# Cross-attention of a decoder on eight cores: value and output weights folded per head, probabilities normalised before they are turned, wide query weights folded into the keys

## The edit

Per head, the masked values times the output weights are made from the context alone (`VW`, 5 chunks of 128 rows per half of the heads), so that weighing gives the output itself; the output's turning, `Vb`, the spreading constants and their load go. The sums (DVE) and the division move ahead of the turning, the division to POOL for all units but the last. In the wide stage the query weights are multiplied into the masked keys as well, so that the scores come from `xnT` directly; its context work, up to the folded keys and the masked values, is done in the favor stage. That stage also makes its values without a turning and `proj` in one DVE instruction.

```diff
+class Context:
+    def mask_values(self, dve, half, bank):
+        if self.wide:
+            ...
+            for j in range(4):
+                ins = dve.tensor_tensor(self.VM[:, half, STRIP[j]:STRIP[j] + 2 * SC]..., bank(half)[:, j * SC:(j + 1) * SC]..., ..., ALU.mult)
+        else:
+            dve.scalar_tensor_tensor(self.VM[:, half, 0:HALF * SC]..., bank(0)[:, 0:SC]..., self.piece("bv"), ..., ALU.add, ALU.mult)
+    def fold_keys(self, pe, i, bank, KM):
+        ...
+        for j in range(3 * i, min(3 * i + 3, self.nj)):
+            ins = pe.matmul(bank(i)[:, j % 3 * 2 * SC:(j % 3 + 1) * 2 * SC], self.w[:, c + j * P:c + (j + 1) * P],
+                            KM[:, 2 * j:2 * j + 2, :].rearrange("p a s -> p (a s)"), start=True, stop=True)
+    def fold_values(self, pe, i, bank):
+        ...
+        for x in range(4 * i, min(4 * i + 4, 2 * NCHUNK)):
+            half, part = divmod(x, NCHUNK)
+            ...   # wide: one or two matmuls
+            ins = pe.matmul(out, self.VM[:, half, P * part:P * (part + 1)], self.w[:, c:c + P], start=True, stop=True)
 def cross_attention(core, index, pieces, rows, dh, x):
+        def normalise(engine, u, done):
+            engine.tensor_tensor(by_head(u), by_head(u), rden[:, u, :].unsqueeze(2).to_broadcast([P, HU, SC]), ALU.mult)
             @block.gpsimd
+                for u in range(NU - 1):
+                    pool.wait_ge(summed, u + 1)
+                    normalise(pool, u, normed)
+                    if u >= LAG_ADD - 2 and u % 2 and ahead.next is not None:
+                        ahead.power(pool, (u - LAG_ADD + 2) // 2)
             @block.tensor
-                    turn_o: pe.transpose(turned_o, both, ident); out: pe.matmul(result, OT[...], weight("wo", j), ...)
+                def turn(u):
+                    pe.wait_ge(normed, u + 1)          # the last unit: last_normed
+                    ...
+                def weigh(u):
+                    for c in range(NCHUNK):
+                        ins = pe.matmul(out, PTs[:, u % 3, c, :], context.VW[:, half, c, :], start=(half == 0 and c == 0), stop=False)
+                for r in range(NU + LAG_WEIGH):
+                    if r < NU:
+                        scores(r)
+                    if r == 1:
+                        for i in range(3):
+                            context.fold_values(pe, i, bank_vw)
+                    if 0 <= r - LAG_WEIGH:
+                        weigh(r - LAG_WEIGH)
+                    if 0 <= r - LAG_TURN < NU:
+                        turn(r - LAG_TURN)
             @block.scalar
+                    for g in range(2 if u < NU - 1 else 1):      # both parts of PTs kept by ACT
             @block.vector
+                for r in range(NU + LAG_ADD - 1):
+                    if r >= LAG_ADD and (r - LAG_ADD) % 2 == 0:
+                        residual((r - LAG_ADD) // 2)
+                    if r < NU:
+                        maxima(r)
+                    if 1 <= r <= NU:
+                        sums(r - 1)                          # reduce over pr, reciprocal
+                    if r == NU:
+                        normalise(dve, NU - 1, last_normed)
+                    if r < NU:
+                        shift(r)
 def favor_attention(core, index):
-                for h in range(NH):
-                    pool.tensor_scalar(proj[:, h, :], st.piece("proj"), core.const("head8")[:, h:h + 1], 0.0, ALU.mult, ALU.add)
+                context.clear(pool)
             @block.tensor
-                    ins = pe.transpose(ps_t[:, t * P:(t + 1) * P], O[:, t, :], ident)
+                    ins = pe.matmul(ps_k[:, 0, t * P:(t + 1) * P], xnT[:, t * P:(t + 1) * P], st.piece("wv"), start=True, stop=True)
+                context.keys(pe, context_k); context.values(pe, context_v)       # 8 matmuls each
+                context.fold_keys(pe, i, context_f, KM)                          # 8 matmuls in 3 groups
             @block.vector
+                dve.tensor_tensor(proj[:], st.piece("proj")..., core.const("head8")..., ALU.mult)
+                context.mask_keys(dve, t, context_k, KM); context.mask_values(dve, half, context_v)
 def build(nc, ins, out):
-                sp.dma_start(core.spread_all[:], ins["spread"]).then_inc(loaded, 16)
```

More of the change, by code:

```diff
@@ L84 @@
 HALF = NH // 2
-NSPREAD = -(-HALF * SC // P)
-SPREAD, NALLSPREAD = columns(("rows", NSPREAD * P), ("heads", NSPREAD * HALF))
+NCHUNK = 5
+STRIP, STRIPS = (0, 256, 486, 718), 896
 class Core:
@@ L222, in power, with gpsimd @@
                                ALU.pow).then_inc(self.rstd_ready, 1)
-    def gpsimd(self, pool):
+    def gpsimd(self, pool, done=0):
         if self.next is None:
             return
-        for n in range(len(self.order)):
+        for n in range(done, len(self.order)):
             self.power(pool, n)
@@ L850, in cross_attention @@
     nc = core.nc
-    NJ = NH * dh // P
     scale = float(dh) ** -0.5
     wide = dh == 64
-    G, HU = 4, NH // 2
+    G, HU = 4, HALF
     nt = x.shape[1]
     NU = 2 * nt
[L857 to L886, removed]
+    LAG_TURN, LAG_WEIGH, LAG_ADD = 2, 3, 5
+    PARTS = (range(0, 3), range(3, NCHUNK))
     with ExitStack() as ctx:
@@ L890, in cross_attention @@
         ahead = Ahead(st)
+        context = Context(st, index)
         xnT = core.xnT
[L892 to L896, removed]
+        QT = None if wide else st.sb("QT", [P, nt * P])
         sc = st.sb("sc", [P, 2, HU, SC])
-        pr = st.sb("pr", [P, 3, NCH * CW])
-        PTs = st.sb("PTs", [CW, 3, NCH, P])
+        pr = st.sb("pr", [P, 3, NCHUNK * P])
@@ L908, in cross_attention @@
[L908 to L913, removed]
@@ L932, in keep_query_v @@
[L932 to L947, removed]
+        padded, q_made, q_kept = (st.sem(n) for n in ("padded", "q_made", "q_kept"))
@@ L949, in bank_s @@
+        scored, topped, shifted, exped, summed, normed, last_normed = (st.sem(n) for n in (
+            "scored", "topped", "shifted", "exped", "summed", "normed", "last_normed"))
+        turned, kept, last_kept, weighed, out_made, added = (st.sem(n) for n in (
+            "turned", "kept", "last_kept", "weighed", "out_made", "added"))
+        ident = core.const("ident")
         def bank_s(u):
             return ps_s[:, 2 * (u % 2):2 * (u % 2) + 2, 0:G * SC].rearrange("p g (h s) -> p g h s", h=G)
[L953 to L957, removed]
@@ L959, in next_bank, with bank_k, bank_v, bank_vw @@
         def next_bank(t):
             return ps_s[:, t, 0:P]
-        def bank_q(j):
-            return ps_s[:, (j + (0 if wide else 2)) % 4, 0:nt * P]
-        def probabilities(u):
+        def bank_k(n):
+            return ps_t[:, 0, :]
+        def bank_v(n):
+            return ps_t[:, 1, :]
+        def bank_vw(i):
+            return (ps_o[:, 0, :], ps_o[:, 1, :], ps_t[:, 0, :])[i]
+        def by_head(u):
             return pr[:, u % 3, 0:HU * SC].rearrange("p (h s) -> p h s", h=HU)
-        def outputs(u):
-            return ps_o[:, u % 2, 0:HU * dv].rearrange("p (h d) -> p h d", h=HU)
+        def normalise(engine, u, done):
+            engine.tensor_tensor(by_head(u), by_head(u), rden[:, u, :].unsqueeze(2).to_broadcast([P, HU, SC]),
+                                 ALU.mult).then_inc(done, 1)
@@ L984, in _ @@
                 st.arrive(pe)
[L986 to L1006, removed]
-                if not wide:
[L1009 to L1013, removed]
@@ new lines, in scores @@
+                def scores(u):
+                    t, half = divmod(u, 2)
+                    if not wide and u < 2:
+                        pe.wait_ge(q_kept, 1)
+                        pe.wait_ge(context.k_masked, u + 1)
+                    if u >= 2:
+                        pe.wait_ge(shifted, u - 1)
+                    for g in range(2):
+                        h0 = half * HU + g * G
+                        ins = pe.matmul(ps_s[:, 2 * (u % 2) + g, 0:G * SC], (xnT if wide else QT)[:, t * P:(t + 1) * P],
+                                        context.K[:, h0:h0 + G, :].rearrange("p h s -> p (h s)"), start=True, stop=True)
+                    ins.then_inc(scored, 1)
@@ new lines, in turn @@
+                def turn(u):
+                    if u < NU - 1:
+                        pe.wait_ge(normed, u + 1)
+                    else:
+                        pe.wait_ge(last_normed, 1)
+                    if u == 0:
+                        pe.wait_ge(padded, 1)
+                        pe.wait_ge(context.v_kept, 3)
+                    for g in range(2):
+                        if u >= 1:
+                            pe.wait_ge(kept, 2 * (u - 1) + g + 1)
+                        for n, c in enumerate(PARTS[g]):
+                            ins = pe.transpose(ps_t[:, g, n * P:(n + 1) * P], pr[:, u % 3, c * P:(c + 1) * P], ident)
+                        ins.then_inc(turned, 1)
@@ new lines, in weigh @@
+                def weigh(u):
+                    t, half = divmod(u, 2)
+                    if u < NU - 1:
```

(156 more changed lines are left out.)

321 lines of the change are left out of this document (139 added, 182 removed).

## The program it belongs to

```python
q, k, v = heads(xn @ Wq + bq), heads(ctx @ Wk + bk), heads(ctx @ Wv + bv)   # wide: no biases
attn = softmax(q @ k.T / sqrt(dh))              # 16 heads x 512 x 77
y = concat(attn @ v) @ Wo + bo                  # wide: y * tanh(gate)
```

## Baseline

| | |
|---|---|
| median of 3 runs (range) | 1055.18 us (1055.09 to 1058.34) |
| profiled execution: time; span of its slowest core | 1055.07 us; 1053.3 us |
| busy PE / DVE / ACT / POOL | 81% / 66% / 39% / 29% of the span |
| stage 1 (narrow), first work to next stage's | 93.3 to 134.5 us |
| stage 3 (favor) | 183.6 to 229.2 us |
| stage 4 (wide) | 229.2 to 299.0 us |
| stage 7 (narrow) | 810.0 to 850.0 us |
| stage 10 (narrow, 4 units) | 996.7 to 1021.0 us |

### Its profile

One profiled execution on the slowest core, in us unless ns is written; L12 is line 12 of the kernel. 1 busy time (PEld: TensorE's weight loads), 2 busy tenths in 40 slices (PEclk: granted clock), 3 DMA queues, 4 the chain that ended last, 5 costly groups with the idle time before them and its releaser, 6 DMA issues. The chain is left out here.

```text
span 1053.3 us, 15694 instructions; the slowest of 8 cores (1049.5 to 1053.3 us)
## 1 busy us (share of the span) xinstructions
PE 857.8 (81%) x4936; PEld 673.3 (64%) x4936; DVE 698.2 (66%) x2526; ACT 413.3 (39%) x997; POOL 307.8 (29%) x512
## 2 busy tenths in 40 slices
PE   6898897879989887778586785867898889899887
PEld 3565766447869765556475574756776758666567
DVE  4655645547631259999999999999991721454255
ACT  3552342313244355444343343334332344453333
POOL 1000031310021215354635455546571011210013
PEclk9897989869989899989899797989568979879889
DMA  4003000222030000000000000000001220000030
GB/s 116 1 1 120 2 22 1 81 70 91 1 115 1 11 1 1 1 1 1 1 1 1 0 2 1 1 1 2 2 1 61 104 90 1 11 1 1 26 110 7
DMA packets 2820, 27.95 MB, mean 27 GB/s; under 512 B 561, under 2 KB 817, under 8 KB 1714
## 3 DMA queue, kind: packets, MB, share of 16 engines
q1 hardware_dynamic: 2738, 26.94, 7.4%
HBM read 26.81 MB, written 0.13 MB: 26 GB/s over the span
## 5 line engine op out<-in xcount | busy, mean ns | idle before, releaser
L2434 DVE MAX8 top<-arena_even 128x8 f32<-128x192 f32 (+30 forms) x473 | 163.2, 386 | 0.0
L2439 DVE MATCH_REPLACE8 arena_even<-top,arena_even 128x264 f32<-128x264 f32 (+46 forms) x409 | 153.3, 382 | 0.0
L221 POOL TENSOR_TENSOR ln_rstd<-ln_var,consts 128x1 f32<-128x1 f32 x44 | 25.0, 568 | 389.0 <-DVE ln_var L191 386.9
L2327 ACT ACTIVATE arena_odd<-Dk,nb 128x264 f32<-128x264 f32 (+31 forms) x64 | 36.1, 564 | 145.5 <-POOL Dk L2122 145.3
L2207 PE MATMUL ps_c<-post_over,arena_odd 128*128 128x128 f32 (+1 forms) x384 | 71.4, 321 | 16.4 <-ACT AT L2347 9.3
L1524 DVE SCALAR_TENSOR_TENSOR X<-ps_y,cw,X 128x128 f32<-128x128 f32 x90 | 25.7, 345 | 82.4 <-PE ps_y L1354 82.4
L2186 PE MATMUL ps_m<-arena_even 128*128 128x264 f32 (+55 forms) x112 | 47.4, 510 | 40.2 <-ACT arena_even L2301 40.2
L2207 PEld LDWEIGHTS ps_c<-post_over,arena_odd 128*128 128x128 f32 (+1 forms) x384 | 55.0, 208 | 26.4 <-issue 12.9
L2035 PE MATMUL ps_c<-QB,KT 128*128 128x128 f32 (+1 forms) x336 | 51.5, 317 | 22.9 <-ACT AT L2347 22.1
L2120 POOL TENSOR_SCALAR Dk<-Dt,kth 128x520 f32<-128x520 f32 (+24 forms) x25 | 49.4, 1976 | 70.5 <-DVE kth L2450 70.5
L2035 PEld LDWEIGHTS ps_c<-QB,KT 128*128 128x128 f32 (+1 forms) x336 | 47.6, 220 | 23.6 <-issue 23.5
(11 more groups left out here) (421 smaller groups left out, 2140.2 us busy)
## 6 DMA issues: line engine op xcount, KB each, us to landing
arena_even<-w_dram SPq DMA_DIRECT2D x1, 4180.0 KB, 16.0
arena_odd<-w_dram SPq DMA_DIRECT2D x1, 4100.0 KB, 15.4
arena_odd<-w_dram SPq DMA_DIRECT2D x1, 3460.0 KB, 13.5
arena_even<-w_dram SPq DMA_DIRECT2D x1, 3076.0 KB, 12.6
arena_even<-w_dram SPq DMA_DIRECT2D x1, 2944.0 KB, 12.0
arena_odd<-w_dram SPq DMA_DIRECT2D x1, 2306.0 KB, 10.3
arena_even<-w_dram SPq DMA_DIRECT2D x1, 2057.5 KB, 9.5
arena_even<-w_dram SPq DMA_DIRECT2D x1, 1024.0 KB, 10.2
```

What stands on the lines that cost most here:

```text
L2327: act.activation(A[:, g % 4, 0:w], Dk[:, g % 3, 0:w], ACT.Exp, bias=nb[:, g % 4:g % 4 + 1], scale=scale, accum_out=den[:, g % 4:g % 4 + 1] ...
L2434: dve.max(eight(g, r, half), source(g, r, half)).then_inc(step[g % 2], 1)
L2439: dve.match_replace(source(g, 1, half), eight(g, r, half), source(g, r, half), -BIG).then_inc(step[g % 2], 1)
```

## On the chip

Change in run time: -0.17%.

The changed kernel takes 1053.52 us (median of 20 runs) against 1055.35 us for the kernel before (20 runs beside it): ratio 0.9983, 95% interval 0.9976 to 0.9991. The forecast of 1016 us was wrong: 1.8 us came where 39 were expected.

What follows compares the result with a forecast made beforehand. The prediction took the wide stage to hold the time, its units bound by VectorE and a slightly longer ring through GpSimd. Savings of 33 (wide) + 6 (narrow) + 1 (first load) - 1 (favor) = 39 us gave 1016 us, between 1003 and 1028.

Steps and rivals of the forecast that it cites:

- the units get no shorter, the tail does: Narrow stages: unit length unchanged, the tail's end moves from 132.9 to about 130 us.
- turning and the next scores wait behind it on TensorE, so I take 2.85 us a unit: Wide stage: GpSimd's multiplication of 1.5 to 2.4 us, with turning and scores queued behind it, sets 2.85 us a unit.
- the sum: Whole kernel: forecast savings of 33 + 6 + 1 - 1 = 39 us.
- The wide stage, forecast at 33 us less: Wide stage: work ends near 264 us instead of 297.2 us, 33 us saved.
- The first maximum: Wide stage: the first maximum starts near 230.4 us instead of 245.81, as keys, values and query tiles leave the stage.
- From it to the end of the last shift, forecast at 25.5 us: Wide stage: eight units with two residuals between them take about 25.5 us, to 256 us.
- the tail from there to the last normalised tile, forecast at 7.5 us: Wide stage: exponential, sum, division, turning, weighing, residual and normalisation take about 7.5 us, ending near 264 us.
- The narrow stages, forecast at 3 us less in each of the two of eight units and nearly nothing in the short one: Stages 1 and 7: 3 us saved in each by an earlier first maximum and shorter tail; stage 10: nearly nothing.
- The favor stage and the first load: Favor stage gains some 3 us, gives them back, perhaps 1 more, for 24 context matmuls; the lost first load saves 1.
- The way to a slower kernel that was named: GpSimd well over 4 us a multiplication: 28 units at 4.5 us give back 46 us, about 1062 us; chance of slower 0.03.

## Afterwards

### Why the prediction was wrong

- **Main cause of the outcome: the order in ScalarE's queue.** The change's new loop takes the exponential of unit r first and copies out the turned probabilities of unit r-2 after it; the old loop had the copies first. Weighing, turning and the next scores stand behind those copies in TensorE's queue, so the scores of a unit waited for the exponential of a unit two earlier. Swapping the two back in the changed kernel, with nothing added or removed, took it to 1025.7 us beside 1065.75 us for the kernel before (0.962, against 0.998 for the change as it was); swapping them in the narrow stages alone gave 0.967 and left the wide stage as long as it was; doing the swap the other way round in the old kernel made that 2.6% slower (interval 1.5 to 3.8%).
- **The step that failed** was "the units get no shorter, the tail does": it took a unit of a narrow stage as unchanged by the new loop. In the first narrow stage (core 3, the seven steps from the first shift to the last) a unit went from 2.56 to 3.74 us, which is 8.3 of the 9.3 us that this stage lost. In the wide stage the same omission sits in "turning and the next scores wait behind it on TensorE, so I take 2.85 us a unit": it followed the ring through GpSimd and left out the one through ScalarE. In the steady part of the narrow stage that ring was 6.87 us for two units, while VectorE had about 2.5 us of work in each besides the residual.
- **A second effect came with it and was not in the sum at all: the clock.** The stalls left TensorE idle for up to 2.3 us at a time; the granted clock of a narrow stage was 0.74, against 0.87 before, and ten weighing matmuls took up to 2.5 us instead of 1.38. Idle matmuls in those gaps, with the order kept, gave 1.5% back (ratio 0.983 to the kernel before), and the first narrow stage went from 50.4 to 46.3 us, nearly all of it behind the last shift. Of the 10.2 us that the order costs there (50.4 to 40.2 us), 3 to 6 remain at a high clock: with idle matmuls in both, the swap took the stage from 46.3 to 43.1 us, and against the swap without them it is 46.3 to 40.2. The rest is the low clock. The two are not cleanly apart, since the idle matmuls take time themselves.
- **The wide stage, forecast at 33 us less**, gave 25.4 us on core 3: 69.8 to 44.4 us. The first maximum came after 2.5 us instead of 16.6, where 1.2 had been forecast. From it to the end of the last shift, forecast at 25.5 us, it took 28.1; the tail from there to the last normalised tile, forecast at 7.5 us, took 12.2 and is the largest miss of the three. With the copies first these are 24.5 and 9.0 us and the stage takes 37.5 us, 32.3 less: close to the forecast, though the tail is 1.5 us above its term even then.
- **The narrow stages, forecast at 3 us less in each of the two of eight units and nearly nothing in the short one**, took 9.3, 9.2 and (of four units) 5.6 us more on core 3: that is 30 of the 37 us missing. With the three of them put back as they were and the wide one changed, the ratio to the kernel before is 0.976 (0.973 to 0.980). With the copies first they take 40.2 and 38.9 us against 41.1: 1 to 2 us less, and the short one, with the stage behind it, still 2 us more. Even so the units of the first one are longer than before, 3.06 us against 2.56 (3.5 us in all), and the shorter tail, 11.5 us against 15.0, only makes up for that: the first two steps, 1.54 us each in the old kernel, are 2.87 and 4.15 us, now that a sum stands in each round and the folding of the values ahead of the third scores. So the step missed apart from the order, too.
- **The favor stage and the first load**, forecast at 1 us lost and 1 gained: 1.5 us lost, and the first stage starts 2.1 us earlier on core 3. It is not a gain that lasts there, since that stage takes 82.8 to 85.3 us, by core, in both kernels (on core 3 82.8 before and 85.3 after).
- **The way to a slower kernel that was named**, GpSimd above 4 us a multiplication, did not happen: 1.22 us in all 24. The page "GPSIMD Engine Reference" of the Trainium skill (section 3.1, Elementwise) has GpSimd 1.96 times as long as VectorE for an add of two inputs of 2048 elements; here, for a multiplication of 616, it is 1216 to 799 ns, 1.52 times, and the measurement decides.

With the order of the copies put right, the ratio of 0.962 is 1016 us on the scale of 1055.35, just the total forecast. Part of that agreement is luck. On core 3, 5.6 us of the 40 gained came from three stages that the change does not touch (49.0 to 47.3, 67.4 to 66.8 and 78.2 to 74.9 us), where nothing was forecast, and the three narrow stages gave 1 us together where 6 were forecast. As written, the kernel could not reach it, since its loop order was overlooked.

### What to carry to other kernels

When a software-pipelined loop is rewritten, write down for each engine which operation of which unit stands first in a round, and follow the ring through every in-order queue, not only through the operations that are new; an engine that is 39% busy can set the pace by order alone. Where a producer's result for an older unit and work for a newer one meet in one queue, the older one goes first, if the others wait for it. Here a stall of TensorE was paid twice, in the wait and in the lower clock after it, so a small change of order moved the time by several per cent. Matmuls that do nothing, put into the gaps, brought part of the clock back, but cost 3 to 5 us a stage once the order was right: mend the order first.

### What the runs showed of the hardware

ScalarE did not take ready work past a waiting instruction: copies whose input was ready at 104.07 us started at 106.64, right after an exponential that had waited for its shift. The page "TensorE: Matmul & The Clock Gate" of the Trainium skill (section "Architectural detail: the array is 16× 32×32, not 1× 128×128") says that ScalarE and VectorE take their queues in strict order, and the trace agrees.

The same 400 matmuls of the old wide stage ran at a granted clock of 0.92 or of 0.71 by the place of one ScalarE instruction alone; TensorE's busy time went from 61.6 to 81.6 us. In the changed kernel the tail of a narrow stage shows the low level longest, core 3:

```profile
113.00:125.00 12.00, 10.76 (x68) 8.16 (x66) 10.22 (x24) 4.11 (x9) 5.15 (x6) 1.00 0.00 0
127.00:140.00 13.00, 10.84 (x48) 8.62 (x46) 3.96 (x14) 2.03 (x6) 1.16 (x2) 0.55 0.00 0
```

From 113 to 125 us the clock is 1.00, from 127 to 140 us 0.55 on average, after a gap of 1.9 us ahead of the weighing at 126.68. With the copies first no weighing behind the last shift came after more than 0.7 us of idle, and the clock of that tail (117.4 to 128.9 us) was 1.00.

GpSimd's multiplication of 128x616 took 1214 to 1218 ns in all 24, with VectorE busy for over 0.5 us beside each of them; VectorE's own reductions and shifts stayed at 0.75 to 0.80 us.
